# A two-layer conditioned transformer on one core: maxima one piece later, and other orders at the start, between the layers and at the end

### What does this kernel compute?

```python
def layer0(x, c):   # 16 heads of 18 channels; attention runs over the 16 heads of one token
    shift_a, scale_a, gate_a, shift_m, scale_m, gate_m = split(silu(c) @ ada_w + ada_b, 6)
    h = layernorm(x) * (1 + scale_a) + shift_a
    q, k, v = heads(h @ qkv_w + qkv_b)
    attn = softmax(einsum('nthd,ntkd->nthk', q * scale, k))
    x = x + gate_a * (rows(einsum('nthk,ntkd->nthd', attn, v)) @ proj_w + proj_b)
    h = layernorm(x) * (1 + scale_m) + shift_m
    return x + gate_m * (gelu(h @ fc1_w + fc1_b) @ fc2_w + fc2_b)      # fc1: 288 -> 1152

def layer1(x, c):   # 16 heads of 18 channels; attention runs over the 256 tokens of each head
    ...             # as above with rmsnorm, tanh(gate_a), tanh(gate_m), and
    q, k = rmsnorm(q) * qg * scale, rmsnorm(k) * kg
    attn = softmax(einsum('bhqd,bhkd->bhqk', q, k))
    ...             # gelu with the tanh approximation
```

### Which lines change?

In the second layer the pairs of score products stand behind pieces 0, 2, 4, 6 (1, 2, 4, 6 for the first unit of that layer, which step 7 handles), not behind -1, 1, 3, 6, and the transpose of the maxima stands behind piece 10, not 9. In step 0 ScalarE's queue issues the load of the first MLP weight behind the maxima, not ahead of all pieces. In step 6 the store of the second layer's gates goes ahead of the other transfers of the step. In step 9 ScalarE rounds the second layer's w2 behind pieces 4, 5 and 6, not 0, 1 and 4. The last unit's output is stored in two halves. In step 16 TensorE gets 10 products of 128x512 that nothing reads ahead of its wait for the residual, and 6 more ahead of the first MLP product.

```diff
--- before.py
+++ after.py
@@ -82,7 +82,9 @@
 def max_after(u, front):
 
     if layer_of(u) == 1:
-        return ((-1, 1, 3, 6), 9) if front else ((-1, 0, 2, 4), 6)
+        if u == NB:
+            return (1, 2, 4, 6), 10
+        return ((0, 2, 4, 6), 10) if front else ((-1, 0, 2, 4), 6)
     return (2, 5), 8
 
 
@@ -312,8 +314,14 @@
 
             def store_x(u):
                 to = x_mid if layer_of(u) == 0 else out
-                sp.wait_ge(x_mlp, 2 * u + 2)
-                sp.dma_start(to[u % NB].rearrange("(t p) d -> p t d", p=P), xr[:, u % 2, :, :]).then_inc(stored, 16)
+                rows = to[u % NB].rearrange("(t p) d -> p t d", p=P)
+                if u < NU - 1:
+                    sp.wait_ge(x_mlp, 2 * u + 2)
+                    sp.dma_start(rows, xr[:, u % 2, :, :]).then_inc(stored, 16)
+                else:
+                    for t in range(NT):
+                        sp.wait_ge(x_mlp, 2 * u + t + 1)
+                        sp.dma_start(rows[:, t, :], xr[:, u % 2, t, :]).then_inc(stored, 16)
 
             def store_gates(layer):
                 sp.wait_ge(rows_set, 2 * layer + 2)
@@ -395,6 +403,8 @@
                     stack_rows(X, 0)
                     stack_rows(X, 1)
                     stack_tail(X)
+                if n == 6:
+                    store_gates(1)
                 if O == 7:
                     sp.wait_ge(pj_ps, 2 * NB)
                     load_wproj(1)
@@ -419,8 +429,6 @@
                     store_x(G)
                 if 1 <= n < 6:
                     load_piece(n)
-                if n == 6:
-                    store_gates(1)
                 if is_unit(R) and layer_of(R) == 0 and n > 0:
                     stack_rows(R, 0)
                     stack_rows(R, 1)
@@ -464,7 +472,7 @@
             v_to_dram(1)
             for n in range(0, NU + 2):
                 step(n)
-            sp.wait_ge(stored, 16 * NU)
+            sp.wait_ge(stored, 16 * (NU + 1))
 
         @block.gpsimd
         def _(pool):
@@ -888,8 +896,6 @@
                     w1_high(1)
                 if is_unit(X) and layer_of(X) == 0:
                     order_q(X, 1)
-                if n == 0:
-                    load_w1(0)
                 if second:
                     o_copy(S, 3)
                 if is_unit(O) and not is_unit(R):
@@ -901,6 +907,8 @@
                     if i >= front:
                         m = i - front
                         gelu(O, m)
+                        if G == 7 and m == 0:
+                            w2_high(1, 2)
                         if m in (3, 6):
                             g_high(O, m // 3 - 1)
                         if O == 7 and m == 5:
@@ -920,8 +928,8 @@
                             values_out(R, i - 4)
                         if i in (2, 5):
                             squares(R, i // 3)
-                        if G == 7 and i in (0, 1, 4):
-                            w2_high(1, (0, 1, 4).index(i))
+                        if G == 7 and i >= 4:
+                            w2_high(1, i - 4)
                     if n == 1 and i == 4:
                         for c in range(3):
                             w2_high(0, c)
@@ -930,6 +938,8 @@
                     if i == turn:
                         negate_max(X)
                         max_rows(X)
+                        if n == 0:
+                            load_w1(0)
                     if n == 0 and i == turn:
                         act.wait_ge(b2_chain, 2)
                         blocks_high(wproj_raw, wproj, 0, wp_in, WP_DMAS, wp_hi, 2, D)
@@ -1619,6 +1629,11 @@
                 if part == 3:
                     ins.then_inc(f2_ps, 1)
 
+            def keep_busy(bank, count):
+
+                for _ in range(count):
+                    pe.matmul(ps[:, bank, :], ones_r[:, :], ones_r[:, :].unsqueeze(1).to_broadcast([P, 4, P]), start=True, stop=True)
+
             def step(n):
                 R, X, S, O, G = n + 2, n + 1, n, n - 1, n - 2
                 late_heads = is_unit(X) and layer_of(X) == 1
@@ -1676,6 +1691,8 @@
                 if first:
                     for g in range(4):
                         prob_v(S, g)
+                if O == NU - 1:
+                    keep_busy(S0, 10)
                 if is_unit(O):
                     pe.wait_ge(gated_done, 2 * O + 2)
                     transpose_z(O, 1)
@@ -1683,6 +1700,8 @@
                     scores(S, 7)
                 down(6)
                 down(7)
+                if O == NU - 1:
+                    keep_busy(S0, 6)
                 if second:
                     prob_v(S, 2)
                     prob_v(S, 3)
@@ -1712,11 +1731,6 @@
                     if 0 <= n < 6 and i == min(turn + 2, pieces - 1):
                         condition_piece(n, X)
 
-            def keep_busy(bank, count):
-
-                for _ in range(count):
-                    pe.matmul(ps[:, bank, :], ones_r[:, :], ones_r[:, :].unsqueeze(1).to_broadcast([P, 4, P]), start=True, stop=True)
-
             pe.wait_ge(ones_set, 1)
             keep_busy(W1, 16)
             pe.wait_ge(const_in, 16 * 4)
```

### Where does the old version spend its time?

One profiled execution on the slowest core, in us unless ns is written; L12 is line 12 of the kernel. 1 busy time (PEld: TensorE's weight loads), 2 busy tenths in 40 slices (PEclk: granted clock), 3 DMA queues, 4 the chain that ended last, 5 costly groups with the idle time before them and its releaser, 6 DMA issues.

```text
span 712.9 us, 14729 instructions
## 1 busy us (share of the span) xinstructions
PE 643.9 (90%) x5630; PEld 567.6 (80%) x5630; DVE 439.1 (62%) x854; ACT 405.2 (57%) x703; POOL 339.4 (48%) x371
## 2 busy tenths in 40 slices
PE   7798779999999998787999987999999999999976
PEld 6675668999998987676887866878787978878866
DVE  4643654757565755666767766677686868564330
ACT  2225366656566656445475765757576675757522
POOL 4305628525252526247082675826547281824433
PEclk8977779999999999899899998999999999999999
DMA  7557965454545466203232543321304132320100
GB/s 212 126 101 177 182 146 123 84 135 85 135 81 139 88 153 134 59 2 100 75 89 73 165 99 111 88 81 44 110 19 118 52 96 56 85 68 10 42 26 17
DMA packets 105643, 67.50 MB, mean 95 GB/s; under 512 B 43575, under 2 KB 101465, under 8 KB 105574
## 3 DMA queue, kind: packets, MB, share of 16 engines
q1 hardware_dynamic: 95182, 53.91, 31.5%
q0 software_dynamic: 5184, 8.00, 4.8%
q10 hardware_dynamic: 5208, 4.65, 2.4%
HBM read 30.27 MB, written 7.11 MB: 52 GB/s over the span
## 4 chain that ended last, share of the span: by engine, by line
PE 37%; DVE 17%; SPq 14%; POOL 11%; DMA 8%; issue 7%; ACT 5%; ACTq 1%; POOLq 0%; DVEq 0%
PE ps L1392 10%; SPq L360 10%; PE ps L1598 8%; PE ps L1618 5%; POOL g_lo L536 3%; DVE mx L1118 3%; PE ps L1508 2%; PE ps L1435 2%; DVE z L1050 2%; SPq L344 2%; POOL qk_row L544 2%; DMA stack<-qk_h 2%; POOL stack L499 2%; DVE rs L1104 2%; DMA gate_a<-gates_scratch 2%
## 5 line engine op out<-in xcount | busy, mean ns | idle before, releaser
L536 POOL TENSOR_TENSOR g_lo<-g_y,g_hi 128x768 fp32r<-128x768 f32 x48 | 88.0, 1842 | 183.7 <-ACT g_hi L793 183.7
L1598 PE MATMUL ps<-hs,w 128*128 128x256 f32 (+1 forms) x1008 | 136.9, 291 | 6.4 <-ACT g_y L788 3.3
L1598 PEld LDWEIGHTS ps<-hs,w 128*128 128x128 f32 (+1 forms) x1008 | 127.2, 193 | 12.7 <-ACT g_y L788 6.1
L769 ACT ACTIVATE prob<-ps 128x1024 f32<-128x1024 f32 x96 | 95.0, 1024 | 39.1 <-PE ps L1542 19.6
L788 ACT ACTIVATE g_y<-ps 128x256 f32<-128x256 f32 x144 | 54.8, 383 | 71.0 <-PE ps L1598 65.9
L1618 PE MATMUL ps<-w,g_hi 128*128 128x288 f32 x576 | 91.8, 302 | 0.0
L1392 PE MATMUL ps<-wqkv,hs 128*128 128x288 f32 (+1 forms) x448 | 76.8, 325 | 8.4 <-ACT qk_row L736 7.1
L1118 DVE TENSOR_REDUCE mx<-ps 128x4 f32<-128x1024 f32 x64 | 75.1, 1220 | 13.7 <-PE ps L1508 13.7
L1618 PEld LDWEIGHTS ps<-w,g_hi 128*128 128x128 f32 x576 | 79.9, 188 | 2.6
L1392 PEld LDWEIGHTS ps<-wqkv,hs 128*128 128x128 f32 (+1 forms) x448 | 68.0, 209 | 12.7 <-ACT qk_row L736 7.5
L521 POOL TENSOR_TENSOR hs<-y,hs 128x512 fp32r<-128x512 f32 x32 | 47.8, 1493 | 37.5 <-DVE hs L1060 37.5
(11 more groups left out here) (144 smaller groups left out, 1193.5 us busy)
## 6 DMA issues: line engine op xcount, KB each, us to landing
stack<-qk_h SPq DMA_DIRECT2D x84, 126.0 KB
stack<-qk_l SPq DMA_DIRECT2D x42, 126.0 KB
stack<-qk_h POOLq DMA_DIRECT2D x40, 126.0 KB, 3.9
w_raw<-in_w SPq DMA_DIRECT2D x6, 432.0 KB, 6.1
stack<-qk_l POOLq DMA_DIRECT2D x20, 126.0 KB, 4.7
xp<-in_x SPq DMA_DIRECT2D x16, 144.0 KB, 4.6
v_scratch<-qk_row SPq DMA_DIRECT2D x16, 144.0 KB, 3.3
v_sb<-v_scratch SPq DMA_DIRECT2D x8, 288.0 KB, 5.7
```

Of the source, the lines that this page charges most:

```text
L536: pool.tensor_tensor(g_lo[:, 3 * j:3 * j + 3, :], g_y[:, (u + j) % 2, :, :], g_hi[:, 3 * j:3 * j + 3, :].bitcast(F32), ALU.subtract).then_ ...
L769: act.activation(prob[:, at:at + 2, :], ps[:, bank:bank + 2, :], ACT.Exp).then_inc(exp_done, 1)
L1598: ins = pe.matmul(ps[:, (W0, W1)[m % 2], 0:TOK], w1[0:rows, b, m * P:(m + 1) * P], hs[0:rows, 1, a, :], start=(n == 0), stop=(n == len(PAS ...
```

### What were the times without the change?

| | |
|---|---|
| median of 3 executions | 719.05 us (718.5, 719.05, 722.53) |
| profiled execution, its own time | 714.73 us |
| its span in the profile | 712.9 us |
| PE (TensorE) busy | 643.9 us, 90% |
| DVE (VectorE) busy | 439.1 us, 62% |
| ACT (ScalarE) busy | 405.2 us, 57% |
| POOL (GpSimd) busy | 339.4 us, 48% |
| mean granted TensorE clock | 0.943 of full speed |

### What did the forecast say?

A full second-layer step (about 40 us) was taken as paced by a loop of transfers, maxima and norms, despite TensorE 90% busy. Gains of 2.8 + 4 + 1.3 + 1.5 + 0.3 + 1 = 10.9 us gave 708 us, between 703 and 714.

### Faster or slower?

Change in run time: -1.4%.

The changed kernel takes 708.51 us (median of 4 executions, 704.58 to 711.81) against 718.77 us (715.6 to 722.53) of the kernel before: a ratio of 0.9855, with a 95% interval of 0.9807 to 0.9902, all of it below 1. The forecast was 708 us.

The account below looks back on a forecast made before the run.

Parts of the forecast that it names:

- The end: Step 16: dummy products fit into the idle time, and 4.70 us at a clock of 0.64 become about 3.2: 1.5 us gained.
- the store in halves: End of the kernel: storing the last unit's output in two halves gives 0.3 us.
- The steps between the layers: Steps 6 and 7: 1.3 us from storing the gates first, 2.8 us from two pieces filling the wait before the pair.
- the gates stored first: Step 6: of the 3.17 us that TensorE waits for ScalarE, 1.3 are the store of the gates.
- The first unit's pair: Step 7: the 3.61 us wait takes in two pieces, avoiding low clock between pairs; maxima end about 2.8 us earlier.
- The pairs in the full steps: Second layer's full steps: transfers and maxima pace the loop, so moving the pair gains 0 us over six steps, within 1.
- The first step: Step 0: ScalarE's copies come about 1 us earlier, but the moved weight load meets the gate fetch, which may cancel it.
- the w2 order: Step 9: w2 asked for behind piece 4 is nearly there, but the MLP's activations start later: 4 us gained.

### Why was the prediction right?

The forecast was 708 us (703 to 714), by a sum of gains at single places with no gain from the pairs in the full steps. Measured: 708.51 us, a ratio of 0.9855 (0.9807 to 0.9902).

**The main cause.** ScalarE no longer blocks on a weight in the step between the layers. Before, it asked for the second layer's w2 behind the first piece of step 9 and stood still for 5.88 us, and TensorE behind it for 3.91 us, which waited for ScalarE to copy the rows of q and k out of PSUM. With the rounding behind pieces 4, 5 and 6 ScalarE stands still 1.27 us. That order alone took the kernel to 712.57 us against 717.54, a ratio of 0.9918 (0.9874 to 0.9962), and steps 9 and 10 from 88.81 to 84.62 us; in the eight traces of this study (the kernel before, the changed one and six with a part of the change) the three kernels that have the order need 84.35 to 84.95 us for these two steps, the five that don't 88.7 to 88.9. The forecast was 4 us for it, and 4.2 us is what the traces show (5.9 us by the timed ratio, interval from 2.7).

**The end.** The forecast had 1.5 us from the clock and 0.3 from the store in halves. With 16 products that nothing reads in the idle time of the last step, the granted clock stayed at 1.00 where it had been 0.64 over 4.7 us, and 52 products of the last MLP took 6.55 us, not 8.05 to 8.83. In the traces the end is 1.4 to 3.1 us shorter, and all of it is in and around these products: the store in halves shows nothing (4.24 us from the last sum to the end of the span before, 4.25 after). In timed runs this part alone had a ratio of 0.9939 (0.9912 to 0.9965), 4.4 us. The mechanism of the clock was right, and its size was read from one execution, in which the low clock had cost less than in two of the other four kernels without this part; what the timed gain has beyond the 3.1 us stays open. The Trainium skill, "TensorE: Matmul & The Clock Gate", Part 1, says that a gate lets the array have 1.2 or 2.4 GHz by how busy it has been, and that the point of the change varies between executions of one kernel; the traces here agree, with stretches at a granted clock of 1.00 and of 0.50 (80 to 90 us of the changed kernel) and the same 52 products at 8.05, 8.06, 8.07, 8.63 and 8.83 us.

**The steps between the layers.** The forecast had 2.8 us in step 7, for the two pieces that now fill the wait for the stack transfer, and 1.3 us in step 6, for the gates stored first. Steps 6 to 8 took 127.8 us with the whole change and 131.15 before (3.3 us); in all traces it is 127.3 to 128.2 us in the three kernels with both parts and 130.6 to 133.0 in the five others. With all pairs moved and the gates first, and nothing else, the kernel had a ratio of 0.9964 (0.9928 to 1.0), 2.6 us. So the sum of 4.1 us was somewhat high, and it is split otherwise than forecast. The gates did at least their part: TensorE's wait for ScalarE in step 6 is 1.2 to 1.8 us in the three kernels that store them first and 2.8 to 3.6 in the five that don't. The first unit's pair was priced too high. Its wait of 3.61 us became 1.73, but steps 7 and 8 together, which took 82.4 to 83.3 us without it, took 82.6 with this pair moved alone and 81.0 to 81.8 with the later pairs moved too: 1.0 us by the medians, against 2.8. The reason given was half wrong, as the low clock was to go away with the wait: two pieces did fill it at full clock (14 products in 2.02 us), but with this pair moved alone 14 products took 3.73 us later in the same step, and step 8's own pair, still ahead of piece 0, waited 1.61 us for its transfer. Which of the two parts the timed 2.6 us belong to was not tried.

**The pairs in the full steps.** The forecast was 0 us over six steps, give or take 1, because the chain of waits ran through the transfers and not through TensorE. That holds: with the later pairs moved alone the kernel took 718.84 against 717.54 us, a ratio of 0.9992 (0.9961 to 1.0023), and the six steps 249.9 us, before 249.6. The pair was to start 0.15 us later against its transfer; it starts about 0.5 us later. Before, the last transfer was issued at 549.45 us, took 1.86 us, and the pair began at 551.36. After, the last issue is at 506.46, which with 1.86 us makes 508.3, and the pair begins at 508.90, when TensorE is through with piece 0. VectorE gets some of it back, since its eight maxima with the head sums between them take 12.0 us (509.45 to 521.43), before 12.3 (551.90 to 564.16). In the last three of the six steps the net is a loss of about 0.2 us each: 121.1 to 121.3 us for steps 11 to 13 in four kernels with the pairs moved, 120.4 to 120.7 in four without.

**The first step: a gain that did not come.** The forecast gave the later load of the first MLP weight a gain of 1 us, as ScalarE's copies would come earlier, and named its meeting with the gate as what might take that back. The gain is not there: from the first of these copies to that of the maxima ScalarE needs 10.6 us with the late load and 10.4 to 10.9 in the seven kernels without. Instead step 1 took 47.19 us, and 44.01 with the load put back (42.9 to 45.3 in all seven kernels with the load at its old place). Two things are seen there, and only the second counts. The three issues take 4.13 us of ScalarE's list where they took 1.3, and the projection weight's rounding, behind them, comes later and holds TensorE up for 4.86 us. But behind that VectorE still waits 5.98 us for the gate, so this delay is hidden. The gate came 12.46 us after its issue, with the load put back 10.66 (7.6 to 11.2 in the seven kernels); that makes 1.8 of the 3.2 us. The other 1.4 us are a stretch at low clock behind the gate, which three of the seven show too. So these two traces, of one execution each, give the late load a cost of 1.8 us through the gate. The whole change with the load put back had a ratio of 0.982 (0.977 to 0.987), 705.52 us, against 0.9855 (0.9807 to 0.9902) for the change: the same direction, some 2.5 us, with intervals that overlap. That the late load slows the gate is likely, and not shown beyond chance: the gate's time differs by up to 3.7 us among the kernels without it.

**Why the sum still came out.** By the timed ratios the first step was about 3.5 us off (a gain of 1 forecast, some 2.5 lost) and the steps between the layers 1.5 us (4.1 forecast, 2.6 measured); to the other side the end was off by 2.6 us (1.8 forecast, 4.4 measured, interval from 2.5) and the w2 order by 1.9 (4 forecast, 5.9 measured, interval from 2.7). Products of the measured parts, 0.9918 for the w2 order, 0.9939 for the end and 0.9964 for pairs and gates, make 0.9822, and the whole without the late load measured 0.982. That the total hit within a microsecond is luck: the misses cancelled, and the executions of one kernel spread over 7 to 11 us here.

### What carries over to other kernels?

A wait of an engine for data is worth what the chain of waits says, not its length: 0.9 us of TensorE's idle time in every step was worth nothing, and one block of another engine on a weight, once, was worth 4 us. Work that waits for a late transfer belongs behind the work that others wait for. The same holds for a loss: three issues held up ScalarE's list, and TensorE behind it, for over 4 us, and the step still ended by the gate, so look for the wait that ends last before you price a delay. Where executions of one kernel spread by 1%, compare traces step by step and with more than one kernel that leaves the step as it was, and time each part alone.

### What did the runs show of the hardware?

- The cost of issuing a transfer depends on the moment. The same three issues of the MLP weight took 1.3 us at 68.9 us of the span and 4.13 us at 80.3. The DMA engines' mean busy share was 0.43 in the first stretch (of the kernel with the load put back) and 0.76 in the second, but this share does not explain it: at 0.87 (71.9 to 77 us) SyncE's issues took 0.77 to 0.88 us each. One issue on SyncE's queue took 2.31 us at 80 us with the late load, and one took 2.36 us at the like place in a kernel without it, so it needs no late load. Why the issues differ was not tried.
- One of VectorE's short operations is held up beside GpSimd. In each full step one operation of the head norms on 128x64 elements takes 1.73 to 1.91 us where its like take 0.23, and ends within 0.1 us of GpSimd's subtraction. VectorE and GpSimd before:

```profile
565.28 1.75 DVE L1104 SCALAR_TENSOR_TENSOR rs<-rt,rs 128x64 f32<-128x64 f32 x1
...
565.01 1.93 POOL L536 TENSOR_TENSOR g_lo<-g_y,g_hi 128x768 fp32r<-128x768 f32 x1 [12.86 <-ACT g_hi L793]
```

  and after, where in this step it hits another one:

```profile
522.80 1.74 DVE L1111 TENSOR_TENSOR rt<-rs,ss 128x64 f32<-128x64 f32 x1
...
522.54 1.91 POOL L544 TENSOR_TENSOR g_lo<-g_y,g_hi 128x768 fp32r<-128x768 f32 x1 [13.39 <-ACT g_hi L801]
```

  The Trainium skill, "GPSIMD Engine Reference", Specifications, says that GpSimd shares its way to SBUF with VectorE, with contention for VectorE's instructions in a 2-port perf mode or with two SBUF inputs; both operations here have two, and the trace agrees, though no run takes GpSimd's operation away. In step 9 of the changed kernel two operations with one input (L1106 and L1107) took 1.88 and 1.76 us beside GpSimd's; whether they ran in such a mode the trace doesn't say. In the kernel before, these 1.5 us are in the chain of waits in three of the steps 10 to 13, and no part of this change goes at them.
- Products that nothing reads cost nothing in idle time: 10 of them took 2.47 us of a wait of 2.62 us, the transposes behind that wait began 12.6 us into the step with them and without, and the 52 products that follow ran at a granted clock of 1.00, without them of 0.71 to 0.79.
